# Expert stages on one core: resident weights copied by GpSimd, 39 blocks of 256 tokens, paired stores

## The diff under test

An expert's weights are no longer loaded for each block. All eight experts' weights of stage "b" (8 x 642 float32 in each partition) are loaded by one DMA in attention_one to a tile `keep.early`, and those of stage "d" (8 x 768) by one DMA at the end of attention_two to the place of `spread_line`. GpSimd reads the expert's number to a register and copies that expert's slice to one of the four w tiles. The blocks are of 256 rows, and there are 39 of them; the loop over them is unrolled. A step of TensorE multiplies all hidden parts of a block ahead of the output part of the block before. The gated evictions take 128 x 512 as before, the ReLU evictions 128 x 256, the transposed rows 128 x 256, the results 128 x 256. The results of two blocks go to DRAM in one DMA. SyncE waits for a transpose (turn_ps), not for the output matmuls, ahead of a load of rows. GpSimd's work on `spread_line` stands in its steps: reading, splitting and writing the parts in steps 3 to 7, the 16 spreads in steps 10 to 25. Some tiles of the attention stages lie in `keep.early` too. The core of the diff:

```diff
 REGION = NB * N + GROUP
-BLOCKS = NB * N // GROUP + E
+BLOCK = 2 * P
+BLOCKS = NB * N // BLOCK + E - 1
+WB = FH + FH // P + FH // P * W + W
+WD = 2 * FH + FH // P * W
 SPARE = E * REGION
 ROWS = SPARE + GROUP
 EPS = 1e-5
...
-        ph = [vp_last[:, 0:N], vp_last[:, N:2 * N]] + [sb(f"ph{i}", [P, N]) for i in range(2)]
-        rnd = [sb(f"rnd{i}", [P, N]) for i in range(2)]
-        sine = [sb(f"sine{i}", [P, N]) for i in range(2)]
+        six = [keep.early[:, i * N:(i + 1) * N] for i in range(6)]
+        ph = [vp_last[:, 0:N], vp_last[:, N:2 * N]] + six[0:2]
+        rnd, sine = six[2:4], six[4:6]
         coeffs = sb("coeffs", [TAPS, NF])
...
+                def load_experts():
+                    sp.wait_ge(sem("pos_read"), 2)
+                    sp.wait_ge(sem("line_out"), 16)
+                    sp.dma_start(keep.wb, io["wb"].rearrange("e p f -> p e f")).then_inc(sem("experts_in"), 16)
...
-def experts(nc, g, keep, tag, src, dst, weights, gated):
+def experts(nc, g, keep, tag, src, dst, wall, gated):
...
-    ALL = OUT + CHUNKS * W + (0 if gated else W)
+    ALL = WD if gated else WB
+    TB = BLOCK // P
...
         return g.sem(f"{tag}_{name}")
...
-        bank = [ctx.enter_context(nc.psum_tensor(f"{tag}_bank{i}", [P, GROUP], F32)) for i in range(8)]
+        bank = [ctx.enter_context(nc.psum_tensor(f"{tag}_bank{i}", [P, CHUNKS * BLOCK], F32)) for i in range(8)]
         turn_ps, gate_ps, h_ps = bank[0:2], bank[2:4], bank[4:6]
-        y_ps = [b[:].rearrange("p (t w) -> p t w", t=T) for b in bank[6:8]]
+        y_ps = [b[:, 0:TB * W].rearrange("p (t w) -> p t w", t=TB) for b in bank[6:8]]
...
-        x = [sb(f"x{i}", [P, T, W]) for i in range(4)]
+        x = [sb(f"x{i}", [P, TB, W]) for i in range(4)]
         w = [sb(f"w{i}", [P, ALL]) for i in range(4)]
-        xT = [sb(f"xT{i}", [P, GROUP]) for i in range(2)]
-        gate = [sb(f"gate{i}", [P, GROUP]) for i in range(2)]
-        h = [sb(f"h{i}", [P, CHUNKS, T, P]) for i in range(2)]
-        y = [sb(f"y{i}", [P, T, W]) for i in range(4)]
-        def loop(eng, step):
-            for k in range(4):
-                step(at(k, 4), [k >= n for n in range(5)])
-            with eng.Fori(0, BLOCKS // 4 - 1) as i:
-                for s in steps(i, 4, 4):
-                    step(s, [True] * 5)
-            for k in range(BLOCKS, BLOCKS + 4):
-                step(at(k, 4), [k - n < BLOCKS for n in range(5)])
+        xT = [sb(f"xT{i}", [P, BLOCK]) for i in range(2)]
+        gate = [sb(f"gate{i}", [P, CHUNKS * BLOCK]) for i in range(2)]
+        h = [sb(f"h{i}", [P, CHUNKS, TB, P]) for i in range(2)]
+        y = [sb(f"y{i}", [P, 2, TB, W]) for i in range(2)]
+        def loop(step):
+            for k in range(BLOCKS + 4):
+                step(at(k, 4), [0 <= k - n < BLOCKS for n in range(5)])
         def which(eng, table, n, top):
             return eng.value_load(table[0:1, bass.ds(n, 1)], min_val=0, max_val=top)
         def rows_of(name, first):
-            return io[name][bass.ds(first, GROUP), :].rearrange("(p t) w -> p t w", t=T)
...
+            return io[name][bass.ds(first, BLOCK), :].rearrange("(p t) w -> p t w", t=TB)
         with nc.Block(no_gpsimd_drain=True) as block:
...
             def _(sp):
                 def step(s, on):
                     if on[0]:
-                        e = which(sp, keep.expert, s.b, E - 1)
                         r = which(sp, keep.row, s.b, SPARE)
-                        need(sp, sem("y_ps"), s.b - 3)
-                        if not gated:
-                            need(sp, sem("y_ready"), s.b - 3)
+                        need(sp, sem("turn_ps"), s.b - 3)
                         sp.dma_start(x[s.par][:], rows_of(src, r)).then_inc(sem(f"x_in{s.par}"), 16)
-                        sp.dma_start(w[s.par][:], io[weights][bass.ds(e, 1)].rearrange("o p f -> p (o f)")
-                                     ).then_inc(sem(f"w_in{s.par}"), 16)
-                    if on[4]:
-                        b = s.back(4)
-                        sp.wait_ge(sem("y_ready"), b.b + 1)
-                        sp.dma_start(rows_of(dst, GROUP * b.b), y[b.par][:]).then_inc(sem(f"y_out{b.par}"), 16)
-                loop(sp, step)
-                for k in range(4):
-                    sp.wait_ge(sem(f"y_out{k}"), 16 * BLOCKS // 4)
+                    if on[4] and (s.b % 2 == 1 or s.b - 4 == BLOCKS - 1):
+                        store((s.b - 4) // 2)
+                def store(q):
+                    n = min(2, BLOCKS - 2 * q)
+                    sp.wait_ge(sem("y_ready"), 2 * q + n)
+                    pair = io[dst][2 * BLOCK * q:2 * BLOCK * q + BLOCK * n, :].rearrange("(k p t) w -> p k t w", k=n, t=TB)
+                    sp.dma_start(pair, y[q % 2][:, 0:n]).then_inc(sem(f"y_out{q % 2}"), 16)
+                loop(step)
+                for k in range(2):
+                    sp.wait_ge(sem(f"y_out{k}"), 16 * (((BLOCKS + 1) // 2 + 1 - k) // 2))
             @block.gpsimd
             def _(pool):
+                own = Own(pool, sem("pool_own"), sem("pool_passed"))
                 g.clear_past()
+                def line_read():
+                    pool.dma_start(whole[:], io["line_d"].rearrange("h n -> (h n)").rearrange("(p n) -> p n", p=P)
+                                   ).then_inc(sem("whole_in"), 16)
+                def line_split(a):
+                    if a == 0:
+                        pool.wait_ge(sem("whole_in"), 16)
+                    own.did(nc.gpsimd.tensor_copy(lparts[:, a], whole[:]))
+                    own.wait()
+                    rest = whole[:] if a == 0 else lparts[:, 2]
+                    own.did(nc.gpsimd.tensor_tensor(rest, whole[:], lparts[:, a], ALU.subtract))
+                    own.wait()
+                def line_write():
+                    pool.dma_start(io["lparts_d"].rearrange("a p n -> p a n"), lparts[:]).then_inc(sem("line_out"), 16)
+                def line_spread(n):
+                    LAST = LINE - ARRAY
+                    k, a = n // (LINE_PARTS + 1), n % (LINE_PARTS + 1)
+                    first, past = LINE // PIECES * k, min(LINE // PIECES * (k + 1), LAST)
+                    if n == 0:
+                        pool.wait_ge(sem("line_out"), 16)
+                    flat = keep.line[:].rearrange("r h d n -> r (h d n)")
+                    src = bass.AP(io["lparts_d"].tensor, a % LINE_PARTS * LINE + first, [[1, ARRAY], [1, past - first]])
+                    pool.dma_start(flat[ARRAY * a:ARRAY * (a + 1), first:past], src).then_inc(sem("line_in"), 16)
+                PIECES = 4
+                SPREADS = PIECES * (LINE_PARTS + 1)
+                def step(s, on):
+                    if on[0]:
+                        e = which(pool, keep.expert, s.b, E - 1)
+                        need(pool, sem("y_ps"), s.b - 3)
+                        if not gated:
+                            need(pool, sem("y_ready"), s.b - 3)
+                        apart(pool, sem("pool_passed"))
+                        nc.gpsimd.tensor_copy(w[s.par][:], wall[:, bass.ds(e, 1), :].rearrange("p o f -> p (o f)")
+                                              ).then_inc(sem("w_ready"), 1)
+                    if not gated:
+                        if s.b == 3:
+                            line_read()
+                        if s.b in (5, 6):
+                            line_split(s.b - 5)
+                        if s.b == 7:
+                            line_write()
+                        if 10 <= s.b < 10 + SPREADS:
+                            line_spread(s.b - 10)
+                loop(step)
                 if not gated:
-                    split_line(pool)
-                    spread_line(pool)
+                    pool.wait_ge(sem("line_in"), 16 * SPREADS)
             @block.vector
             def _(dve):
...
                 def step(s, on):
                     if on[1] and gated:
                         b = s.back()
-                        for c in range(CHUNKS):
-                            dve.wait_ge(sem("gate_ready"), CHUNKS * b.b + c + 1)
-                            if c == 0:
-                                need(dve, sem("y_ps"), b.b - 1)
-                            v.tensor_tensor(h[b.par % 2][:, c].rearrange("p t n -> p (t n)"), h_ps[c][:], gate[c][:], ALU.mult
-                                            ).then_inc(sem("h_ready"), 1)
+                        dve.wait_ge(sem("gate_ready"), b.b + 1)
+                        need(dve, sem("y_ps"), b.b - 1)
+                        v.tensor_tensor(h[b.par % 2][:].rearrange("p c t n -> p (c t n)"), h_ps[b.par % 2][:], gate[b.par % 2][:], ALU.mult
+                                        ).then_inc(sem("h_ready"), 1)
                     if on[2]:
                         b = s.back(2)
                         dve.wait_ge(sem("y_ps"), b.b + 1)
-                        need(dve, sem(f"y_out{b.par}"), 16 * b.half)
+                        dst_y = y[b.b // 2 % 2][:, b.b % 2]
```

(111 more changed lines are left out.)

7 lines of the change are left out of this document (4 added, 3 removed).

## What the kernel has to compute

```
x = _layernorm(x + L0_attn(x))
x = _layernorm(x + L0_ffn(x))
x = _layernorm(x + L1_attn(x))
x = _layernorm(x + L1_ffn(x))

# L0_ffn: W1 is (8, 128, 256), W2 is (8, 256, 128)
probs = softmax(tokens @ Wr + br);  expert = argmax(probs)
y = relu(tokens @ W1[expert] + b1[expert]) @ W2[expert] + b2[expert]
out = y * probs[expert]

# L1_ffn, the routed part: wg and wu are (8, 256, 128), wd is (8, 128, 256)
top_id = argmax(x @ gate_w.T);  xs = x * sigmoid(max(x @ gate_w.T))
routed = (silu(xs @ wg[top_id].T) * (xs @ wu[top_id].T)) @ wd[top_id].T
out = shared(x) + routed
```

## The kernel as it stood

| what | value |
| --- | --- |
| median time of 3 executions | 1955.71 us |
| the profiled execution's own time | 1954.81 us |
| its span | 1953.0 us |
| PE busy | 1765.3 us (90%) |
| PE weight load busy | 928.8 us (48%) |
| DVE busy | 1329.1 us (68%) |
| ACT busy | 1163.1 us (60%) |
| POOL busy | 790.0 us (40%) |
| DMA moved | 247.94 MB, mean 127 GB/s |
| DMA rate in slices 11 and 12 of 40 (488 to 586 us) | 243 and 256 GB/s |
| b_w load, to landing | 24 x 321 KB, 4.7 us |
| d_w load, to landing | 24 x 384 KB, 3.1 us |

### One profiled run, no edit

How to read it: one execution, slowest core, us unless ns; L and a number is a source line. 1 busy time by engine, 2 the same in 40 slices (tenths; PEclk the granted TensorE clock), 3 DMA queues, 4 the chain that set the end, 5 groups by cost and what they waited for, 6 DMA issues and landing times. The chain is left out here.

```text
span 1953.0 us, 46348 instructions
## 1 busy us (share of the span) xinstructions
PE 1765.3 (90%) x15436; PEld 928.8 (48%) x15436; DVE 1329.1 (68%) x4230; ACT 1163.1 (60%) x2932; POOL 790.0 (40%) x1109
## 2 busy tenths in 40 slices
PE   7899999985885799999999999999999997599796
PEld 6477777764553133333333333333333333366453
DVE  4689999965112688777887778777787782333387
ACT  5788888862332276777777777677776675132221
POOL 0667777764102122543334333344333322100286
PEclk9999999987897599999999999999999999699898
DMA  3464333540893244344443434434443332344243
GB/s 104 159 196 145 131 130 131 200 164 33 243 256 111 80 119 128 88 129 116 126 133 88 127 114 128 123 97 126 115 131 113 93 103 66 101 165 157 86 128 93
DMA packets 147359, 247.94 MB, mean 127 GB/s; under 512 B 20869, under 2 KB 49557, under 8 KB 146597
## 3 DMA queue, kind: packets, MB, share of 16 engines
q1 hardware_dynamic: 138068, 220.80, 36.7%
q0 software_dynamic: 9072, 24.41, 4.4%
HBM read 198.16 MB, written 121.96 MB: 164 GB/s over the span
## 5 line engine op out<-in xcount | busy, mean ns | idle before, releaser
L1953 DVE CUSTOM_DVE_ANT_0 c_sums<-c_s,bias 128x512 f32<-128x512 f32 x1024 | 668.8, 686 | 193.4 <-PE c_s L1564 131.4
L1771 ACT ACTIVATE c_pT<-c_u 128x512 f32<-128x512 f32 x1024 | 555.9, 595 | 262.6 <-PE c_u L1582 254.4
L1582 PE MATMUL c_u<-spread_line,c_pick 128*32 128x512 bf16 x4096 | 316.1, 386 | 8.2 <-DMA spread_line<-tops_d 8.2
L1596 PE MATMUL c_o<-c_pT,c_vst 128*32 128x256 f32 x4096 | 311.0, 380 | 2.5 <-ACT c_oT L1781 0.6
L543 ACT ACTIVATE v<-a_bank,gain 128x64 f32<-128x64 f32 x1024 | 220.6, 374 | 23.9 <-DVE vp L776 22.6
L1564 PE MATMUL c_s<-c_kst,c_qst 64*128 64x512 bf16 x1024 | 225.2, 394 | 4.7 <-DVE c_tops L1953 2.0
L1572 PE MATMUL c_u<-c_qst,c_kst 64*128 64x512 bf16 x1024 | 206.8, 378 | 1.0 <-issue 0.7
L1596 PEld LDWEIGHTS c_o<-c_pT,c_vst 128*32 128x32 f32 x4096 | 120.2, 110 | 116.8 <-issue 20.4
L1582 PEld LDWEIGHTS c_u<-spread_line,c_pick 128*32 128x32 bf16 x4096 | 61.7, 94 | 202.6 <-issue 188.4
L395 PE MATMUL a_bank<-wv,xT 128*128 128x512 f32 x256 | 142.5, 642 | 13.2 <-ACT v L543 12.2
L1564 PEld LDWEIGHTS c_s<-c_kst,c_qst 64*128 64x128 bf16 x1024 | 54.2, 93 | 182.1 <-DVE c_tops L1953 113.9
(11 more groups left out here) (279 smaller groups left out, 2993.0 us busy)
## 6 DMA issues: line engine op xcount, KB each, us to landing
xs_d<-in_zeros SPq DMA_DIRECT2D x16, 2048.0 KB, 9.0
zs_d<-in_zeros SPq DMA_DIRECT2D x16, 2048.0 KB, 10.3
spread_line<-tops_d SPq DMA_DIRECT2D x256, 64.0 KB
parts_d<-c_parts SPq DMA_DIRECT2D x32, 384.0 KB
c_kst<-parts_d SPq DMA_DIRECT2D x256, 48.0 KB
c_qst<-parts_d SPq DMA_DIRECT2D x256, 48.0 KB
d_w<-in_wd SPq DMA_DIRECT2D x24, 384.0 KB, 3.1
b_w<-in_wb SPq DMA_DIRECT2D x24, 321.0 KB, 4.7
```

The costliest lines, as they stand in the source:

```text
L1582: mm = nc.tensor.matmul(u_ps[bank_of(n)][ARRAY * k:ARRAY * (k + 1), :].rearrange("k (t q) -> k t q", t=T), pick[:, c, k, :], line[:, G * j ...
L1596: mm = nc.tensor.matmul(o_ps[ARRAY * i:ARRAY * (i + 1), half * 2 * P:(half + 1) * 2 * P], vst[s.par][:, c, f:f + ARRAY], pT[r % 2][:, i, h ...
L1771: nc.scalar.activation(pT[n // G % 2][:, n % G, :], u_ps[bank_of(n)][:], ACT.Exp).then_inc(sem("exp_done"), 1)
L1953: v.tensor_tensor_reduce(sums[n % 2][:], s_ps[bank_of(n)][:], bias, 1.0, -3.0e38, ALU.add, ALU.max, top_s[j % 2][:, k:k + 1]).then_inc(sem ...
```

## Forecast, written ahead of the run

TensorE was taken to bound stage d and DMA engines near their limit stage b, together about 50 us less; shorter fills and drains give 3 to 5 us, a longer plan costs 1 to 2 us: 1903 us, between 1884 and 1926 us.

## On the chip

Run time went down by 2.7%.

The changed kernel took 1902.74 us (median of 4 executions, 1893.24 to 1903.65), the kernel before, on the same chip, 1956.05 us (4 executions, 1950.34 to 1962.89). The ratio is 0.9727, with a 95% interval of 0.9703 to 0.975: 53 us less. The profiled execution has a span of 1901.4 us, against 1953.0. The time is as forecast (1903 us), but its parts are not.

A forecast was written before the change was run, and what follows sets the result against it.

The forecast's parts named there:

- Stage d goes by columns, a block of half the rows takes half, 2.75 us: Stage d, bound by TensorE: 5.49 us a block falls to 2.75 us, the stage from 132 us to 107 us.
- Stage b at 2.2 us a block, bounded by the transfers' rate: Stage b, DMA engines near their limit at about 250 GB/s: 2.1 to 2.3 us a block, 111 us to 86 us.
- Shorter fills and drains, 3 to 5 us: Starts and ends of the two expert stages: shorter with the change, some 3 to 5 us more gained.
- A longer plan costs 1 to 2 us: The plan of blocks: 39 entries for 24, costing 1 to 2 us.
- the loads of all weights lie beside attention work: Loads of all experts' weights in the attention stages: they run beside attention work; no separate size given.
- GpSimd's copy costs 1.6 us a block and is hidden: GpSimd in both expert stages: copy 0.8 to 0.9 us, register read about 0.65 us, together below TensorE's time.

## Review

### Why the prediction was right

The change made the kernel 53 us faster, 1956.05 to 1902.74 us, and 1903 us had been forecast. The main cause is that stage d, which TensorE fills, does less padded work: 39 blocks of 256 rows are 81% of 24 blocks of 512, and from the first result to the last it took 106.1 us for 126.2. Resident weights are what lets the small blocks pay. With the small blocks alone, and weights fetched for each, stage d took 116.9 us and stage b 131.0 (before: 106.8), and the kernel 1952.51 us, ratio 0.9986; with the residence alone it took 1937.25 us, ratio 0.9895. That the total was met to the microsecond is luck: stage b gained less than forecast, the fills gained more, and a gain in attention_two had not been counted.

- **"Stage d goes by columns, a block of half the rows takes half, 2.75 us".** Right: 106.1 / 38 = 2.79 us, 20.1 us less between first and last result where the forecast's figures give 126.2 - 38 x 2.75 = 21.7. TensorE waited 0.5 us in the stage. With blocks of 512 and resident weights it took 126.3 us, with blocks of 512 and unrolled loops 126.3 us too, so this part is block size.
- **"Stage b at 2.2 us a block, bounded by the transfers' rate".** This is the term that was mis-sized. The forecast gives 106.8 - 38 x 2.2 = 23.2 us less; the trace has 8.0: 98.8 us, 2.6 us a block. (A second trace of the kernel before had 111.5 us, so the gain may be 13 us; the 15 us above the forecast's 38 x 2.2 stay.) The work itself was priced well, 1.93 us a block: where nothing waits, the blocks follow each other every 1.97 us. What failed is that the bytes were counted over the whole stage and not where they move. The 16 copies to the spread tile are issued in 16 steps in a row, and each such step asks for 448 KB of copy, 128 KB of rows and 128 KB of results, 0.72 MB, which in 1.97 us would be 366 GB/s. In that stretch, 52 us long, the DMA engines were 0.89 busy and moved 210 GB/s, before and behind it 0.39 and 0.41; loads of rows took up to 8.8 us to land, and TensorE stood still four times for 17.2 us, with a granted clock of 0.50 in the 2 us behind such a wait. An estimate from these rows: 16 x 0.72 MB at the 222 to 240 GB/s that five other traces show in their stretch of copies are 48 to 52 us, and 22 blocks at 1.97 us 43 us, 91 to 95 us in all; the four kernels that issue the copies in these steps took 96.9 to 98.8 us, and 93.5 us with earlier loads.
- **What the experiments say of that.** With the copies moved behind the last block, the first 38 results came in 75.4 us. With the copies in every second step and the loads issued four steps ahead, the same bytes went through at 218 GB/s where it had been 169 on the mean, and the stage took 75.9 us. The spacing alone gave 91.0 us, the earlier loads alone 93.5, with the DMA engines 0.98 busy at 237 GB/s while the copies moved. With rows of half the length in the same steps it took 98.7 us, so the length of the packets is not it. Nor is the rhythm of four copies and one long wait: with each result stored singly there were 16 waits of at most 2.4 us, 17.1 us in sum, and the stage took 96.9 us. The Trainium skill, "DMA: Bandwidth & Descriptors", section "Issuing engines are not separate DMA queues", says that transfers started by different engines run on the same 16 DMA engines and interleave; the trace agrees: a load by SyncE lands in 2.0 us where GpSimd's transfers are away, and in up to 8.8 us beside them.
- **"Shorter fills and drains, 3 to 5 us".** Too little. From the plan to the first result, b took 12.1 us for 18.1 and d 14.5 for 24.0, 15.5 us less. About 5 us of it stood in the forecast's sum already, which counted 24 and 39 whole blocks and not 23 and 38 intervals, so 8 to 10 us were forecast. The separate runs add up: the residence alone gave 2.2 and 2.6 us (no weights to land ahead of the first matmul), the small blocks alone 3.3 and 6.3 us (half the matmuls to the first result).
- **"A longer plan costs 1 to 2 us", "the loads of all weights lie beside attention work".** Right: the first plan was ready 1.4 us later, and no wait for the weights' loads shows.
- **"GpSimd's copy costs 1.6 us a block and is hidden".** Hidden, yes: made twice, the ratio stayed 0.9731. It is cheaper than said: 0.73 and 0.83 us for the copy, and about 1.0 us with the register read, since four blocks took 4.05 us. The forecast had taken the register read from the gap between two DMA issues of SyncE.
- **Not in the forecast: attention_two, 9.5 us less.** None of its operations changed. The kernel before with nothing but its expert loops unrolled has the stretch between the first and the last eviction of the position bias 10 us shorter in its trace (961.0 for 971.2 us), and VectorE 47 waits to which the profile gives no cause, not 91. With resident weights, moved tiles and looped expert stages the stretch stayed at 970.9 us, so it isn't the place of the tiles. It took 970.9 to 973.4 us in the three traces with looped expert stages and 960.9 to 969.3 us in the eleven others, 7 us apart on the mean. The timed median of the unrolled kernel, 1951.43 for 1956.0 us, has an interval that includes no change. So in the traces attention_two is shorter when the expert loops ahead of it are unrolled; why is open. The Trainium skill, "Runtime: NRT & Kernel Launch", section "Instruction fetch mechanics", says that instructions come in blocks of 16 KiB and that a taken branch to a block not held must wait for it. If that is the cause, where blocks end in attention_two's loop would depend on the code before it. The runs don't show it: the profile counts packets of instructions, 115 on one queue before and 122 after, but ties none to a wait of VectorE.

So the total was met since 15 us missing in stage b were made up by some 6 us more from the fills and 9.5 us that nobody had counted.

### What to carry to other kernels

Count the bytes of a transfer rate step by step, and not over a stage: background transfers that are tied to the steps of a loop come closer together as soon as the loop gets faster, ask for more than the DMA engines move there (366 GB/s for 210 here), and hold up the small loads that the loop waits for. Space them over the whole stage and issue the small loads earlier; here each alone brought stage b from 98.8 us to 91.0 and 93.5 us, both together to 75.9 us and the kernel to 1883.21 us. Smaller blocks save padded work only if what each block fetches doesn't grow with their number.

### What the runs showed of the hardware

Unrolling the loops of a stage shortened the next, unchanged, stage by about 7 us (964.4 for 971.8 us, means of 11 and 3 traces), with 45 to 47 in place of 71 to 91 gaps of VectorE to which the profile gives no cause. With 14 KB and with 7 KB rows of the background copies, in the same steps, TensorE waited 17.2 and 16.6 us for its loads of rows. GpSimd copied 128 x 642 float32 by a register's offset in 0.73 us and 128 x 768 in 0.83 us. A wait of 5.3 us of TensorE was followed by 2 us at a granted clock of 0.50, the lower level of 1.2 GHz, and four matmuls took 1.92 us against 1.03 us.
